# Gate biases of a GNN kernel's slots: written into PSUM by ScalarE instead of by two products of TensorE

### Which function is being tuned?

```python
msg_base = relu(edge_attr @ W1.T + b1) @ W2.T + b2
for _ in range(4):
    msg = msg_base * h[j]                       # j = dst
    agg = segment_sum(msg, i, num_segments=N)   # i = src
    gi = agg @ W_ih.T + b_ih
    gh = h @ W_hh.T + b_hh
    i_r, i_z, i_n = split(gi, 3)
    h_r, h_z, h_n = split(gh, 3)
    r = sigmoid(i_r + h_r)
    z = sigmoid(i_z + h_z)
    n = tanh(i_n + r * h_n)
    h = (1.0 - z) * n + z * h
return layernorm(x + h)
```

### What does the change do?

TensorE makes the biases of banks 1 to 4 once, before the loop. ScalarE copies one such bank to SBUF (`bias_f`) and later, at the end of tick k, for k of 2 and more, copies it twice (128x1024) into the pair of banks of half group k, when the state of k-2 is made. The gates' products add to what stands there, as before, and wait for the copy. The two bias products per half group are gone from TensorE's loop.

```diff
--- before.py
+++ after.py
@@ -218,6 +218,7 @@
         Ds = [carve(HW_) for b in range(2)]
         h_c = [carve(GW) for b in range(2)]
         xi_n = [carve(GW) for b in range(3)]
+        bias_f = carve(4 * P)
         sum_n = [carve(GT) for b in range(2)]
         sq_n = h_c
 
@@ -269,7 +270,7 @@
         for name in (
             "zeros_set", "cols_loaded", "keys_loaded", "weights_loaded", "iotas_set", "masks_set", "dst_set",
             "b2_set", "sort_step", "turn_asked", "turned", "sorted_", "shifted", "columns_set", "run_turned", "mask_made",
-            "mask_stored", "setup_step", "bias_set",
+            "mask_stored", "setup_step", "bias_set", "bias_summed", "bias_saved", "bias_put",
             "xi_got0", "xi_got1", "xi_got2", "xi_got3", "xi_stored", "attr_loaded0", "attr_loaded1", "attr_loaded2",
             "hid_summed", "hid_ready", "base_summed", "base_copied", "base_stored0", "base_stored1", "base_stored2",
             "ones_ready", "ones_used", "split_step", "counted", "s8_ready", "prefixed", "map_step", "map_set",
@@ -790,15 +791,19 @@
                     mm = nc.tensor.transpose(bank[0][:, u * P:(u + 1) * P], xc[G % 3][:, (4 * b + u) * P:(4 * b + u + 1) * P], ident[:, :])
                 mm.then_inc(S["xt_ready"], 1)
 
-            def bias_s(k):
-                if k >= 2:
-                    pe.wait_ge(S["s_h"], k - 1)
+
+            for b in range(2):
                 for h in range(2):
-                    nc.tensor.matmul(bank[1 + k % 2 * 2 + h], ones_bf[:, :], bias_rows[:, :], start=True, stop=False, skip_group_check=True)
+                    mm = nc.tensor.matmul(bank[1 + b * 2 + h], ones_bf[:, :], bias_rows[:, :], start=True, stop=False, skip_group_check=True)
+            mm.then_inc(S["bias_summed"], 1)
 
             def gates_s(k):
                 pe.wait_ge(S["scanned"], k + 1)
                 pe.wait_ge(S["h_copied"], k + 1)
+                if k == 1:
+                    pe.wait_ge(S["bias_saved"], 1)
+                if k >= 2:
+                    pe.wait_ge(S["bias_put"], k - 1)
                 for u in range(4):
                     mm = nc.tensor.matmul(slot_gates[k % 2][:, u, :], X[k % 2][:, u * P:(u + 1) * P],
                                           gate_w[:, :], start=False, stop=(u == 3), skip_group_check=True)
@@ -846,7 +851,6 @@
                 if k is not None:
                     turn_slots(k)
                 if last is not None:
-                    bias_s(last)
                     gates_s(last)
                 if tick < ND:
                     gates_b(tick)
@@ -939,6 +943,17 @@
             for b in range(2):
                 act.wait_ge(S[f"xm_stored{b}"], 16 * (A_TILES // 2))
             act.wait_ge(S["node_saved"], GROUPS)
+
+            act.wait_ge(S["bias_summed"], 1)
+            nc.scalar.copy(bias_f, bank[4][:, :]).then_inc(S["bias_saved"], 1)
+
+            def bias_s(k):
+
+                if k == 2:
+                    act.wait_ge(S["bias_saved"], 1)
+                act.wait_ge(S["s_h"], k - 1)
+                banks = psum[:, (1 + k % 2 * 2) * 4 * P:(3 + k % 2 * 2) * 4 * P]
+                nc.scalar.copy(v3(banks, 2), bias_f.unsqueeze(1).to_broadcast([P, 2, 4 * P])).then_inc(S["bias_put"], 1)
 
             def copy_h(k):
                 act.wait_ge(S["xt_ready"], k + 1)
@@ -1025,6 +1040,8 @@
                     square_s(g)
                 if 1 <= tick <= ND:
                     tanh_b(tick - 1)
+                if k is not None and k >= 2:
+                    bias_s(k)
 
         @block.vector
         def _(dve):
```

### What did one profiled run look like?

How to read it: one execution, slowest core, us unless ns; L and a number is a source line. 1 busy time by engine, 2 the same in 40 slices (tenths; PEclk the granted TensorE clock), 3 DMA queues, 4 the chain that set the end, 5 groups by cost and what they waited for, 6 DMA issues and landing times. The chain is left out here.

```text
span 3794.1 us, 59515 instructions
## 1 busy us (share of the span) xinstructions
PE 3136.6 (83%) x15249; PEld 2229.6 (59%) x15249; DVE 3253.1 (86%) x8099; ACT 2255.5 (59%) x5539; POOL 2762.0 (73%) x2757
## 2 busy tenths in 40 slices
PE   5769969999979888888888888899899998766662
PEld 3432234444457777677777677777777777544552
DVE  7889957777779999889999899998899999998883
ACT  2210048888867666666666666666666666544452
POOL 7787767777757777577777577776676666777776
PEclk8679979999989999999999999999999999888886
DMA  6966668888856666566666566666555444333331
GB/s 97 127 82 74 78 146 244 239 239 243 238 140 162 150 154 154 145 148 153 153 151 151 139 152 152 151 158 151 140 135 133 133 132 131 104 117 115 112 109 54
DMA packets 714045, 548.80 MB, mean 145 GB/s; under 512 B 434422, under 2 KB 590673, under 8 KB 713711
## 3 DMA queue, kind: packets, MB, share of 16 engines
q1 hardware_dynamic: 625903, 444.35, 46.4%
q0 software_dynamic: 87808, 100.64, 13.7%
HBM read 328.56 MB, written 218.81 MB: 144 GB/s over the span
## 5 line engine op out<-in xcount | busy, mean ns | idle before, releaser
L593 POOL DMA_INDIRECT early<-table,src_row x1176 | 1177.0, 1001 | 499.0 <-issue 371.7
L803 PE MATMUL psum<-gate_w,early 128*128 128x256 f32 x3136 | 744.5, 380 | 0.0
L803 PEld LDWEIGHTS psum<-gate_w,early 128*128 128x128 f32 x3136 | 599.6, 191 | 119.6 <-issue 1.9
L820 PE MATMUL psum<-dense,gate_pair 128*128 128x256 f32 x1960 | 529.5, 393 | 168.4 <-ACT dense L966 168.4
L820 PEld LDWEIGHTS psum<-dense,gate_pair 128*128 128x128 f32 x1960 | 364.5, 193 | 257.4 <-ACT dense L966 209.8
L1357 DVE TENSOR_TENSOR_SCAN early<-early,psum 64x512 f32<-64x512 f32 x392 | 495.9, 1265 | 14.1 <-PE psum L790 12.4
L660 POOL DMA_INDIRECT out_dram<-msgb,rep_idx x392 | 413.9, 1056 | 127.6 <-issue 127.6
L593 POOL DMA_INDIRECT early<-xm,src_node x392 | 384.9, 982 | 147.3 <-issue 119.2
L593 POOL DMA_INDIRECT msgb<-x_dram,early x392 | 404.7, 1032 | 119.4 <-issue 119.4
L593 POOL DMA_INDIRECT early<-edge_rows,edge_idx x392 | 376.9, 961 | 132.3 <-issue 125.9
L827 PE MATMUL psum<-dense,gate_pair 128*128 128x256 f32 x980 | 334.8, 425 | 152.1 <-DVE dense L1400 150.1
(11 more groups left out here) (198 smaller groups left out, 6906.3 us busy)
## 6 DMA issues: line engine op xcount, KB each, us to landing
dense<-table SPq DMA_DIRECT2D x487, 128.0 KB
early<-run_mask SPq DMA_DIRECT2D x196, 256.0 KB
table<-early SPq DMA_DIRECT2D x147, 256.0 KB
early<-table SPq DMA_DIRECT2D x147, 256.0 KB
table<-dense SPq DMA_DIRECT2D x146, 256.0 KB, 4.0
table<-dense SPq DMA_DIRECT2D x292, 128.0 KB
xm<-dense SPq DMA_DIRECT2D x98, 260.0 KB, 4.5
early<-slot_x SPq DMA_DIRECT2D x98, 256.0 KB, 2.9
```

The lines of the kernel that those rows point to most:

```text
L593: pool.indirect_dma_start(out=o, out_offset=None, in_=rows, in_offset=bass.IndirectOffsetOnAxis(ap=idx, axis=0)).then_inc(s, 16)
L803: mm = nc.tensor.matmul(slot_gates[k % 2][:, u, :], X[k % 2][:, u * P:(u + 1) * P], gate_w[:, :], start=False, stop=(u == 3), skip_group_c ...
L820: mm = nc.tensor.matmul(bank[5][:, g * BW:(g + 1) * BW], gate_pair[:, g * P:(g + 1) * P], hTb[m % 3], start=True, stop=True)
```

### How fast was the old version?

| what | value |
|---|---|
| time, median of 3 | 3803.61 us (3796.07 to 3808.1) |
| profiled execution, its own time | 3795.85 us |
| span of the profile | 3794.1 us |
| PE (TensorE) busy | 3136.6 us, 83% |
| PEld (weight loads) busy | 2229.6 us, 59% |
| DVE (VectorE) busy | 3253.1 us, 86% |
| ACT (ScalarE) busy | 2255.5 us, 59% |
| POOL (GpSimd) busy | 2762.0 us, 73% |
| L797, the bias products, on PE | 784 of 128x512, 236.4 us, 383 ns each |
| L803, the gates' products, on PE | 3136 of 128x256, 744.5 us, 380 ns each |

### What was predicted before the run?

GpSimd's gathers were to set the light part's pace before, and a loop through ScalarE's copy after; in the heavy part the copy delays the tanh. 3804 + 70 + 86 = about 3960 us; predicted 3955, range 3875 to 4030.

### Did it help?

The kernel now needs 1.8% more time.

The changed kernel took 3869.08 us (median; 3862.06 to 3878.81) against 3799.84 us (3793.32 to 3808.1): a ratio of 1.018, with a 95% interval of 1.0148 to 1.0211.

A forecast was written before the change was run, and what follows sets the result against it.

The forecast's parts named there:

- the light part: Half groups 0 to 277 of the loop: 0.25 us more for each of 278 half groups, 70 us.
- the heavy part: The other 114 half groups: 0.25 us of ScalarE's copy fits before the next tanh, 0.75 us stays; 86 us.
- The removal gives nothing: TensorE in the loop: the two bias products it loses, 0.6 us, lie where it has time to spare.
- The copy's length: ScalarE's added copy of 128x1024: 1.0 us, estimated at 0.83 ns a column from operations of 512 and 256 columns.
- the new loop: Half groups 0 to 277: gates' weight load to end of ScalarE's tanh, 4.25 us, plus 1.0 us copy, closes at 5.25 us.
- the old pace: Half groups 0 to 277 before the change: GpSimd's gathers, about 1.25 us each, eight for two half groups, about 5.0 us a tick.
- The other side: ScalarE, 59% busy, hides the whole copy in waits; gates' products start 0.4 us earlier: 3770 us; chance of faster 0.05.
- The sum: Whole kernel: 3804 + 70 + 86 = about 3960 us.

### Why was the prediction right in direction and too high in size?

The loop runs in ticks, one half group in each. Below, the light part is the ticks of half groups 0 to 277, and the heavy part those of the other 114, whose dense units also need the residual and the normalisation. The slots' tanh is ScalarE's first operation of a tick, and VectorE's GRU difference and scan come behind it.

**Main cause.** The change is slower because it puts a copy of 1.02 us per half group into the order of ScalarE, ahead of the tanh that VectorE waits for and of the gates' products. This is shown by a run with the products left on TensorE and a copy of the same size on ScalarE that nobody waits for: 3881.6 us against 3799.8, +82 us, with the heavy tick at 6.47 us as in the changed kernel (5.97 before), where the change itself cost 69 us. From the first scan to the last its loop took 89 us more than before, and that of the changed kernel 82 us more.

**What failed.** The forecast was 3955 us, 155 over before, and the direction was right. Two terms of its sum were too large: 70 us for the light part, which took the old tick as 5.0 us where it was 5.16 to 5.22 (measured: 31 us in all), and 86 us for the heavy part, which charged 0.75 us for each tick from the wait in one of them (measured: 0.50 us a tick, 51 us in all).

**The removal gives nothing: right.** The forecast was that the two bias products per half group lie in spare time of TensorE. With products and copies both left out the kernel took 3802.6 us against 3799.8 (ratio 0.9968 to 1.0016), although TensorE is 83% busy in the kernel before.

**The copy's length: right.** Estimated 1.0 us from ScalarE's operations of 256 and 512 columns, measured 1020 ns. The Trainium skill, ScalarE: Activation LUTs, section What ACT_TABLE_LOAD costs, gives 186 ns + 0.833 ns a column for an ACTIVATE with immediates, which is 1039 ns for 1024 columns by estimate; the trace's 1020 ns for this COPY agrees within 2%.

**The light part: the new loop right, the old pace wrong.** The prediction closed a loop from the gates' weight load through the sigmoids and the dense tanh to the copy at 5.25 us. The changed kernel's ticks are 5.25, 5.25 and 5.26 us in the three steps. But the prediction took the old tick as 5.0 us, from gathers 1.25 us apart, and it was 5.16 to 5.22 us. In 2000 to 2500 us a gather took 984 ns on average, and with the 0.30 us between two of them eight make 10.27 us for two half groups, or 5.14 us a tick; the 1.25 us were the spacing of the shorter ones alone. The term of 0.25 us a tick (70 us) was in truth some 0.03 to 0.09 us in the steady part, and 31 us in all for the first 278 half groups. 6.6 us of it came in the first 28, where the tick went from 4.99 to 5.23 us: there the base of 5.0 held.

That the gathers were the old pace is shown by taking one of eight away from step 1 on: the ticks of steps 1 and 2 fell from 5.22 and 5.18 to 4.88 and 4.84 us, while the changed kernel with seven gathers stayed at 5.22 us, and the change then cost 127 us instead of 69. So the light part hid most of its loss behind GpSimd. Followed back from the last instruction, the chain of work in the changed kernel with seven gathers is exactly the predicted loop in 1700 to 1900 us. With eight it passes through that loop in some stretches (2000 to 2040 us), through the gathers in others (1600 to 1900 us), and in step 0 through VectorE, the copy and the slots' tanh, so the agreement at 5.25 us is in part luck: several chains are nearly equally long. The run with the spare copy that nobody waits for shows it too: its light ticks took 5.24, 5.36 and 5.24 us, with no wait of the gates for a copy. That this wait matters all the same is shown by the change with the copy put behind the slots' tanh, which delays the gates' products further: the light tick took 5.45 us, and the kernel 3967.9 us.

**The heavy part: mechanism right, size off.** The prediction let 0.25 us of the copy fit before the next tanh in each of 114 ticks and charged 0.75 us for each, 86 us. Measured: +0.50 us a tick (5.97 to 6.47) in the steady stretch, 51 us for the part. Two things were off. First, the copy does not put its whole length between its neighbours: ScalarE began it 0.1 us before the dense tanh ended and the slots' tanh 0.1 us before the copy ended, so that 0.83 us stood between the two tanhs where 0.25 us had stood. That is 0.58 us and not 0.75, and the kind of tick that was read, of 6.01 us, cost 0.57. Second, that tick was not a mean one. By the starts of VectorE's scans, the heavy ticks of the kernel before come in fours of about 5.43, 6.01, 5.12 and 7.36 us; those of the changed kernel of 5.98, 6.58, 5.98 and 7.39 us. Every fourth tick has the ten small operations of VectorE's Newton series (an inverse square root for the normalisation), and there ScalarE waits for VectorE. In order of time in the kernel before:

```profile
2917.15 0.51 ACT L976 ACTIVATE dense<-dense,bi_col 128x256 f32<-128x256 f32 x1
...
2918.66 0.17 DVE L1442 SCALAR_TENSOR_TENSOR rstd<-nt,rstd 128x16 f32<-128x16 f32 x1
2918.75 0.42 DVE L1372 TENSOR_TENSOR psum<-early,psum 128x256 f32<-128x256 f32 x1
...
2919.21 0.37 ACT L960 ACTIVATE psum<-psum 128x256 f32<-128x256 f32 x1 [1.55 <-DVE psum L1372]
```

ScalarE's dense tanh ended at 2917.66, and the slots' tanh began at 2919.21: 1.55 us, which holds the whole copy. So one tick in four costs nothing (0.03 us), and the other three cost 0.55, 0.57 and 0.86 us: on average of the four 0.50 us a tick. The last 15 half groups, whose ticks take about 7 to 11 us in both kernels, cost under 2 us together.

**The other side: it did not come.** The strongest way to a faster kernel was that the copy falls wholly into ScalarE's waits, since it was 59% busy. Half the copy (593 ns, the other bank by a product) nearly does: 3815.5 us against 3799.8, +16 us. The full one does not. In 500 us of the light part VectorE's difference waited 7.8 us for the slots' tanh with half the copy, and 43.3 us with the full one.

**The sum.** The forecast's terms were 70 + 86 = 156 us; the traces have 31 + 51 = 82 us in the loop, and the medians 69 us. The profiled execution of the changed kernel began its loop 16 us earlier than that of the kernel before. In that of the kernel before one gather ahead of the loop took 18.5 us, as in the profiles of the six variants; in that of the changed kernel none of them took over 1.8 us. The cause of this gather's length is open, and so is which of the unprofiled executions had it: the changed kernel's four took 3862, 3862, 3876 and 3879 us.

### What carries over to other kernels?

An engine's busy share (here 59%) doesn't say what fits on it: in a loop where engines hand work round, look in every phase of the loop at the idle time before the next instruction that others wait for, and average over the whole pattern (here four ticks), not over one row. What is saved on an engine that has spare time in each round is worth nothing, however busy it is on the whole. And before charging a new loop, find the true old pace from the starts of one instruction over many rounds: an engine beside the change (here GpSimd with its gathers) can hide a part of the loss, and the loss comes out once that engine is made faster.

### What did the hardware show beyond that?

A ScalarE copy of 128x1024 from SBUF took 1020 ns into PSUM and 1047 ns into SBUF. The Trainium skill, ScalarE: Activation LUTs, section Step-by-step: what each stage is for, calls PSUM the destination of lower latency for ScalarE, and these two means agree with it. TensorE's weight load of the gates started 0.11 us after the end of the copy that the gates' products wait for (2010.38 to 2010.49). Two neighbours in ScalarE's order overlapped in the trace by about 0.1 us: from the start of a copy of 1.02 us to the start of the tanh behind it passed 0.94 us (2979.15 to 2980.09).
